# Score groups of a sparse-attention kernel in one software pipeline over five periods, and the head mask as eight GpSimd instructions

## The edit

The order by slots is replaced by a period for each group, in which every engine works on up to five groups of different age: the scores of the group two ahead are formed, the eight largest of the next group found, the current group's three guesses counted and corrected, the previous group's exact threshold, masks, transposes and value products done, and the group before that divided. All three counts are signs on ScalarE; VectorE no longer counts, and its last pass is cut in two, with a guess between. The buffers of the search (`cur`, `lo`, `hi`, `slope`, `nb`, `bal`) get one copy per group.

q times the head mask is eight GpSimd `tensor_scalar` instructions, one a head, in place of one `tensor_tensor`. Three GpSimd additions per pair go: the embedding's bias and the residual with the projection's bias are now matmuls that accumulate into the same PSUM banks (`residA`, `residB` and a GpSimd copy `h0oA`, `h0oB` of the transposed h). The flag of missed rows is read by VectorE from PSUM in place of a ScalarE copy, and `rows` has 6 wider matmuls in place of 19. Of the programs of ScalarE and TensorE (the last blocks but one of the diff and the last one) only kept and added lines are shown.

```diff
-            def q_masked(k, g, after=True):
+            def q_masked(k, g):
 
                 pool.wait_ge(qk_ok, GROUPS * k + g + 1)
-                if after:
+                if positive(GROUPS * k + g):
                     pool.wait_ge(calm, GROUPS * k + g)
-                pool.tensor_tensor(qm[:], qk[:, 0, 0:TOK].unsqueeze(1).broadcast_to([128, GH, TOK]),
-                                   hmask[:, :].unsqueeze(2).broadcast_to([128, GH, TOK]), ALU.mult).then_inc(qm_ok, 1)
+                pool.sem_inc(passed, 1)
+                for h in range(GH):
+                    ins = pool.tensor_scalar(qm[:, h, :], qk[:, 0, 0:TOK], hmask[:, h:h + 1], None, ALU.mult)
+                ins.then_inc(qm_ok, 1)
+
+            def keep_h0t(k):
+
+                pool.wait_ge(h0t_ok, 2 * k + 2)
+                if positive(k):
+                    pool.wait_ge(att_ok, 2 * k)
+                pool.sem_inc(passed, 1)
+                pool.tensor_copy(h0oA[:], h0tA[:])
+                pool.tensor_copy(h0oB[:], h0tB[:]).then_inc(h0o_ok, 1)
+
+            def lnA(k):
+                pool.wait_ge(lnA_stats, k + 1)
+                pool.sem_inc(passed, 1)
...
+            def period(k, kk, g):
+                if g == 1:
+                    if pair_ok(kk + 1):
+                        ln2(k + 1)
+                    if pair_ok(kk):
+                        keep_h0t(k)
+                if g == 2 and pair_ok(kk - 1):
+                    lnA(k - 1)
+                if is_group(kk, g, 2):
+                    q_masked(*group_at(k, g, 2))
+                if g == 1:
+                    if pair_ok(kk + 2):
+                        ln1(k + 2)
+                    if pair_ok(kk - 2):
+                        scatter(k - 2)
+
...
                                                   op0=ALU.mult, op1=ALU.add))
                 need(v)
                 dve.sem_inc(guess_ok, 1)
-                return v
-
-            def counted(k, g, nth, t0):
-
-                dve.wait_ge(cnt_ok, 2 * (GROUPS * k + g) + nth)
-                return tick(dve.tensor_scalar(cur[:, 1, t0:TILES], bal[:, t0:TILES], -0.5, TOK / 2, ALU.mult, ALU.add))
-
-            def counts(g, v, tiles):
-
-                need(v)
-                for t in range(tiles):
-                    R = rows_of(t)
-                    if t > 1:
-                        need(v - 1)
-                    v = tick(dve.tensor_scalar(junk[0:R, t % 2, :], S[0:R, g, t, 0:TOK], cur[0:R, 0, t:t + 1], None, ALU.is_ge,
-                                               ALU.add, accum_out=cur[0:R, 1, t:t + 1]))
-                return v
-
-            def next_guess(v, newton):
-
-                need(v)
-                tick(dve.tensor_scalar(many[:], cur[:, 1, :], AIM, None, ALU.is_gt))
-                tick(dve.tensor_scalar(few[:], cur[:, 1, :], AIM, None, ALU.is_le))
-                v = tick(dve.tensor_scalar(off[:], cur[:, 1, :], AIM, None, ALU.subtract))
-                need(v)
+
+            def next_guess(k, g, nth):
+
...
+            def smallest_kept(g, tiles, done):
+
+                first, last = tiles[0], tiles[-1]
...
+            kept = [0, 0]
+
+            def period(k, kk, g):
+                if g == 0:
+                    kept[:] = 0, 0
+                if is_group(kk, g, -2):
+                    divided(*group_at(k, g, -2))
+                if is_group(kk, g, -1):
+                    done = {}
+                    smallest_kept(group_at(k, g, -1)[1], range(0, HALF_TILES), done)
+                if is_group(kk, g):
+                    next_guess(k, g, 1)
+                if is_group(kk, g, -1):
+                    kept[0] = threshold(smallest_kept(group_at(k, g, -1)[1], range(HALF_TILES, TILES), done))
+                if is_group(kk, g, 1):
+                    dve.wait_ge(s_evac, n_of(*group_at(k, g, 1), 0) + 1)
+                    dve.sem_inc(calm, 1)
+                    for j in range(SLOTS):
+                        kept[1] = maxima(*group_at(k, g, 1), j)
+                if is_group(kk, g):
+                    next_guess(k, g, 2)
+                if is_group(kk, g, 1):
+                    first_guess(group_at(k, g, 1)[1], kept[1])
+                if is_group(kk, g, -1):
+                    repair(*group_at(k, g, -1), kept[0])
+                    dve.wait_ge(e_ok, group_ok(*group_at(k, g, -1)))
+                    dve.sem_inc(passed, 1)
+                    masks(group_at(k, g, -1)[1])
+                if is_group(kk, g):
+                    next_guess(k, g, 3)
+                if g == 0:
+                    if pair_ok(kk - 2):
+                        gate_mix(k - 2)
+                    if pair_ok(kk + 1):
+                        dve.wait_ge(y_evac, 2 * (k + 1) + 2)
+                        dve.sem_inc(passed, 1)
+                        ln(h0, st2, mv2, ln2_stats)
+                if g == 1:
+                    if pair_ok(kk - 1):
+                        dve.wait_ge(att_ok, 2 * (k - 1) + 2)
+                        dve.sem_inc(passed, 1)
+                        ln(att, stA, mvA, lnA_stats)
+                    if pair_ok(kk - 2):
+                        place(k - 2, kk - 2)
+                    if pair_ok(kk + 2):
+                        ln1(k + 2)
+                if g == 2 and pair_ok(kk - 1):
                     gate_top(k - 1)
-                if g == 2 and j == 0 and pair_ok(kk - 1):
...
-            def signs_of(k, g, nth, t0):
-
-                act.wait_ge(guess_ok, 2 * (GROUPS * k + g) + nth)
+            def signs_of(k, g, nth):
+
+                act.wait_ge(guess_ok, 3 * (GROUPS * k + g) + nth)
                 v = []
-                for t in range(t0, TILES):
+                for t in range(TILES):
                     R = rows_of(t)
...
+            def period(k, kk, g):
+                if g == 0:
                     taken[0] = 0
+                if is_group(kk, g):
+                    signs_of(k, g, 1)
+                if g == 0 and pair_ok(kk - 2):
+                    act.wait_ge(dm_ok, k - 1)
+                    act.activation(e2[:], dm[:], ACT.Exp).then_inc(e2_ok, 1)
+                if g != 1:
+                    if is_group(kk, g, 1):
+                        values(group_at(k, g, 1)[1])
+                    if is_group(kk, g, 2):
+                        prep(*group_at(k, g, 2))
+                if is_group(kk, g, -1):
+                    exps(*group_at(k, g, -1))
+                if is_group(kk, g):
+                    signs_of(k, g, 2)
+                if g == 1:
+                    if pair_ok(kk - 1):
+                        attended(k - 1)
+                    if pair_ok(kk - 2):
+                        placed(k - 2)
+                    if is_group(kk, g, 1):
+                        values(group_at(k, g, 1)[1])
+                    if pair_ok(kk + 1):
+                        transposed(h0tA, h0tB, h0t_ok, (h0o_ok, k + 1) if pair_ok(kk) else None)
+                    if is_group(kk, g, 2):
+                        prep(*group_at(k, g, 2))
+                if g == 0 and pair_ok(kk + 1):
+                    tok1(k + 1, (1,))
+                if g == 2 and pair_ok(kk + 2):
+                    tok1(k + 2, (0,))
+                if is_group(kk, g):
+                    signs_of(k, g, 3)
+                if g == 2 and pair_ok(kk - 1):
                     transposed(h1tA, h1tB, h1t_ok)
                     bank = ma_take()
                     act.activation(lg[:], bank[0:BT, 0:NB * EX].rearrange("p (b e) -> p b e", e=EX),
                                    ACT.Copy).then_inc(lg_ok, 1)
...
+                pe.wait_ge(h0o_ok, k + 1)
                 for im in range(2):
                     bank = ma_wait()
                     for hf in range(2):
                         tok = slice(hf * BT, (hf + 1) * BT)
                         dst = bank[0:BT, hf * EMB:(hf + 1) * EMB]
                         half = slice(64 * im, 64 * im + 64)
+                        own = slice((2 * im + hf) * BT, (2 * im + hf + 1) * BT)
                         pe.matmul(dst, ot[:, im, tok], wpA[:], start=True, stop=False)
-                        ins = pe.matmul(dst, ot[half, 2, tok], wpC[half, :], start=False, stop=True)
-                    ma_done(ins, att_ok, 2 * k + im + 1)
+                        pe.matmul(dst, ot[half, 2, tok], wpC[half, :], start=False, stop=False)
+                        pe.matmul(dst, h0oA[:, own], residA[:], start=False, stop=False)
+                        ins = pe.matmul(dst, h0oB[:, own], residB[:], start=False, stop=True)
...
             def flag(k, g):
 
                 pe.wait_ge(miss_ok, GROUPS * k + g + 1)
-                bank = ma_wait()
-                ma_done(pe.matmul(bank[0:1, 0:TILES + 1], ones_col[:], missed[:], start=True, stop=True), missi_ok, GROUPS * k + g + 1)
-
...
+                if g == 1:
+                    if pair_ok(kk - 1):
                         project(k - 1)
+                    if pair_ok(kk - 2):
+                        rows(k - 2)
```

(145 more changed lines are left out.)

347 lines of the change are left out of this document (114 added, 233 removed).

## The computation

```python
h = layer_norm(layer_norm(patches(x)) @ W + b)            # (64, 196, 192)
q, k, v = split(h @ W_qkv + b_qkv)                        # 12 heads of 16
s = einsum('bhqd,bhkd->bhqk', q, k) * 16 ** -0.5
kth = top_k(s, int(0.4 * 196))[0][..., -1:]
a = softmax(where(s >= kth, s, min_val))
h1 = layernorm(h + (a @ v) @ W_proj + b_proj)
top_vals, top_idx = top_k(h1 @ Wg + bg, 2)
moe = sum over the 2 experts of gate * (relu(h1 @ W1[e] + b1[e]) @ W2[e] + b2[e])
out = layernorm(h1 + moe)
```

## Where the time went without the edit

| | |
|---|---|
| time, median of 3 | 6255.43 us (6253.68 to 6266.69) |
| time of the profiled execution | 6255.95 us |
| its span | 6254.1 us |
| VectorE (DVE) busy | 4417.4 us, 71% |
| TensorE (PE) busy | 4016.9 us, 64% |
| ScalarE (ACT) busy | 2638.7 us, 42% |
| GpSimd (POOL) busy | 1460.8 us, 23% |
| ScalarE signs, L1124 | 1728 instructions, 766.1 us |
| VectorE counts, L713 | 2016 instructions, 694.7 us |
| GpSimd head mask, L548 | 96 instructions, 269.1 us |

### One profiled run, no edit

The page is one execution under the profiler, slowest core; times in us unless marked ns, Lnnn a source line. Parts: engine busy times, 40 slices in busy tenths (PEclk is TensorE's granted clock), DMA queues, the critical chain, the costliest instruction groups (busy, mean ns, idle before and its releaser), DMA issues.

```text
span 6254.1 us, 95531 instructions
## 1 busy us (share of the span) xinstructions
PE 4016.9 (64%) x23960; PEld 3307.0 (53%) x23960; DVE 4417.4 (71%) x20495; ACT 2638.7 (42%) x8255; POOL 1460.8 (23%) x1597
## 2 busy tenths in 40 slices
PE   4666666666665666666656666655548999999200
PEld 3455555555554555555545555544437888888200
DVE  4999989999998998999989998988871111111233
ACT  3554555555554455455545555544431222222111
POOL 2122222222222222222222222222220000000577
PEclk7767666776666666677767676766758999999655
DMA  2011111111111111111111111111002211111233
GB/s 26 11 22 15 18 14 14 16 14 14 20 16 14 15 17 14 14 16 14 14 14 19 16 16 16 14 14 14 6 11 68 60 54 53 54 55 54 74 95 89
DMA packets 733186, 173.99 MB, mean 28 GB/s; under 512 B 625564, under 2 KB 716022, under 8 KB 732896
## 3 DMA queue, kind: packets, MB, share of 16 engines
q1 hardware_dynamic: 707296, 131.24, 11.6%
q0 software_dynamic: 25600, 40.17, 2.4%
HBM read 110.34 MB, written 60.95 MB: 27 GB/s over the span
## 4 chain that ended last, share of the span: by engine, by line
DVE 43%; PE 31%; ACT 11%; issue 6%; POOL 5%; DMA 2%; SPq 1%; DVEq 1%; ACTq 0%; POOLq 0%; another core or an unknown queue 0%
ACT signs L1124 8%; PE psM L1426 6%; DVE junk L713 6%; DVE work L762 5%; DVE work L755 5%; DVE low L768 4%; PE psX L1359 4%; DVE top L680 3%; POOL yg L609 3%; PE psT L1342 3%; PE psS L1327 2%; PE psT L1416 2%; PE psT L1417 2%; DVE st L658 2%; PE psX L1417 2%
## 5 line engine op out<-in xcount | busy, mean ns | idle before, releaser
L1124 ACT ACTIVATE signs<-S,cur 121x196 bf16<-121x196 f32 (+1 forms) x1728 | 766.1, 444 | 862.5 <-DVEq L898 440.2
L1327 PE MATMUL psS<-qk,qm 128*121 128x197 f32 (+1 forms) x2496 | 670.0, 436 | 337.7 <-ACT S L1101 209.3
L1342 PE MATMUL psT<-ident,E 121*98 121x121 f32 (+1 forms) x2496 | 469.8, 344 | 557.8 <-ACT Pt L1135 340.6
L1327 PEld LDWEIGHTS psS<-qk,qm 128*121 128x121 f32 (+1 forms) x2496 | 584.7, 252 | 433.7 <-ACT S L1101 252.8
L713 DVE TENSOR_SCALAR_CACHE_REDUCE junk<-S,cur 121x196 bf16<-121x196 f32 (+1 forms) x2016 | 694.7, 412 | 11.4 <-DVE cur L744 11.4
L1342 PEld LDWEIGHTS psT<-ident,E 121*98 121x98 f32 (+1 forms) x2496 | 334.9, 162 | 686.1 <-issue 536.0
L762 DVE SCALAR_TENSOR_TENSOR work<-work,S 121x196 f32<-121x196 f32 (+1 forms) x1248 | 586.2, 470 | 0.0
L609 POOL DMA_INDIRECT yg<-moe_out,slot_c x256 | 255.2, 997 | 1228.6 <-DMA moe_out<-my 1140.4
L1426 PE MATMUL psM<-w,mh 128*128 128x192 f32 x2544 | 534.5, 332 | 1.5
L548 POOL TENSOR_TENSOR qm<-qk,hmask 128x1568 f32<-128x1568 f32 x96 | 269.1, 2803 | 1065.1 <-DVEq L895 532.0
L1101 ACT ACTIVATE S<-psS 121x394 f32<-121x394 f32 (+1 forms) x672 | 310.3, 473 | 442.2 <-PE psS L1327 439.1
(11 more groups left out here) (250 smaller groups left out, 8538.7 us busy)
## 6 DMA issues: line engine op xcount, KB each, us to landing
xt<-in_x_dram SPq DMA_DIRECT2D x384, 98.0 KB
xin<-moe_in SPq DMA_DIRECT2D x106, 192.0 KB, 2.4
moe_out<-my SPq DMA_DIRECT2D x106, 192.0 KB, 2.0
moe_res<-h SPq DMA_DIRECT2D x32, 294.0 KB
res<-moe_res SPq DMA_DIRECT2D x32, 294.0 KB
out_dram<-res SPq DMA_DIRECT2D x128, 73.5 KB
w<-in_L_ffn_W_dram SPq DMA_DIRECT2D x16, 576.0 KB
w1A<-in_L_ffn_W_dram SPq DMA_DIRECT2D x16, 384.0 KB
```

Of the source, the lines that this page charges most:

```text
L1124: act.activation(signs[0:R, t % 2, :], S[0:R, g, t, 0:TOK], ACT.Sign, bias=cur[0:R, 0, t:t + 1], scale=-1.0, accum_out=bal[0:R, t:t + 1]). ...
L1327: ins = pe.matmul(psS[jj % 2][0:R, i, :], qm[:].rearrange("p h n -> p (h n)")[:, t * TR:t * TR + R], qk[:, 1, :], start=True, stop=True)
L1342: ins = pe.transpose(psP[j % 2][0:BT, i, f, 0:R], E[0:R, t, f * BT:(f + 1) * BT], ident[0:R, 0:R])
```

## Forecast, written ahead of the run

VectorE was taken to bound the attention stage, then a loop through three engines, 44 us a group instead of 46.9. 96 x 3 us = 290 us saved, less about 60 us for filling and draining, gave 6,020 us, range 5,600 to 6,280.

## On the chip

The edit cost 3.7% of the run time.

The changed kernel takes 6488.49 us (median, 6484.64 to 6496.48), the kernel before 6259.15 us in the runs beside it: a ratio of 1.0367, interval 1.0349 to 1.0385. It is 229 us slower where 6,020 us was forecast.

What follows compares the result with a forecast made beforehand.

Steps and rivals of the forecast that it cites:

- VectorE loses about 7 us of counts a group, ScalarE can hold 9 us more: Attention stage: 21 counting instructions a group leave VectorE, about 7 us; ScalarE's idle time holds the 21 signs, 9 us.
- A loop through three engines closes and eats most of it: Third signs, seven rounds, value products, then VectorE to its next second guess: about 41 us, limiting the gain.
- The way named as the strongest to the other side: All waits add up in every period: 49 us a period, kernel near 6,500 us; slower by over 0.2% had chance 0.18.
- The mean is 44 us or a little less, where it was 46.9: Mean time of a group's period in the attention stage, saving 3 us for each of 96 groups, 290 us.
- VectorE's old bound: Attention stage before the change: VectorE sets the time, busy 455.66 of 500 us, with 46.9 us a group.
- The embedding's 7.14 us of matmuls are worth 4 us: In periods with a patch embedding, its matmuls stand behind the flag and ahead of the third signs, adding 4 us.
- The rest of the loop: Seven TensorE rounds, 11 us; value products, some 3 us; VectorE from division to next second guess, some 22 us.
- The two-tensor mask instructions become single ones, worth 1 to 2 us a group with three GpSimd additions gone: On GpSimd, single-tensor mask products and three fewer additions per pair may give 1 to 2 us a group.
- The routing transposes cost 4 us in the last period: In the last period of a pair, the routing transposes add 4 us more to the loop.
- About 60 us for filling a longer pipeline: Filling and draining the longer pipeline takes about 60 us off the 290 us saved.

## Looking back

### Why the prediction was wrong

The prediction said 6,020 us and the kernel took 6488.49, 229 us more than before. The main cause of the measured outcome: the new order makes a period one serial loop through ScalarE, TensorE and VectorE, and puts the whole patch embedding into it in two of three periods. ScalarE ends the second signs (its count of the scores above the second guess), normalises the patches, waits for TensorE to transpose and multiply them, copies the result, and only then begins the third signs, 15.3 us later. With the embedding alone spread over the period, no work added or left out, the kernel took 6034.37 us, 454 us less, and 0.9647 of the kernel before.

The head mask is the second cause. The kernel before with the eight mask instructions alone took 6356.95 us, 102 us more; the changed kernel with the one instruction of before took 6379.71 us, still 125 us more than the kernel before. The two parts add up to 227 of the 229 us.

Point by point:

- *VectorE loses about 7 us of counts a group, ScalarE can hold 9 us more.* Right: VectorE lost 824 us of busy time, 8.6 us for each of the 96 groups, and ScalarE gained 850 us, 8.9 a group. VectorE's busy share of a stretch inside the stage fell from 456 to 348 of 500 us, ScalarE's rose from 260 to 343, and with the embedding spread it was 374 in a faster kernel.
- *A loop through three engines closes and eats most of it.* Right in kind. The division of a group, which opens VectorE's period, waited 196 us for the value products in 30 groups, 37 us in 32 groups before. The way named as the strongest to the other side, periods of 49 us and 6,500 us, is what happened: the mean is 146.8 / 3 = 48.9 us.
- *The mean is 44 us or a little less, where it was 46.9.* This is where the forecast went wrong: the loop was taken to be shorter than VectorE's old bound. The terms given were 41 us for the loop, 4 more for the embedding in two periods, and 4 more for the routing, (41 + 45 + 49) / 3 = 45 us, rounded down to 44; and the parts of the loop, 5.8 us of third signs, 11 of rounds (transposes and scores in turn), 3 of value products and 22 of VectorE, add up to 41.8. Taken as they stand, they leave 1.1 us a group and some 6,210 us, still a gain. Measured were 45.0, 49.1 and 52.7 us, 2.9 to 3.3 us more than even these parts give.
- *The embedding's 7.14 us of matmuls are worth 4 us.* This is the step that failed most: the term that was mis-sized. With the embedding the third signs started 30.9 and 32.4 us after the division, and 24.2 and 23.6 us with it spread: 6.7 and 8.8 us instead of 4. The 454 us are 7.1 us for each of the 64 embeddings. The chain holds more than the matmuls: ScalarE's normalisation, the transposes and their copies. And the matmuls were longer: two bias matmuls per embedding, which the change adds to the same PSUM banks, take 0.9 us each, and the 24 records behind them ran at half clock, 8.2 us, 9.9 us in all. Without the bias matmuls (their term left out of the sum) the kernel took 6286.92 us, 202 us less, where their own length is worth 118. With the same number of bias matmuls over 98 rows instead of one it took 6339.5 us, 149 us less; in these two kernels the records behind the bias ran at a higher clock.
- *The rest of the loop.* The rounds and the value products took less than their price. In the first period of a pair 10.9 us pass from the end of the third signs to the next division, where the sum had 14; in the last, with the routing, 16.0, where it had 18. VectorE's part, from the division to the guess that the third signs wait for, was 24 us and not 22, even with the embedding spread.
- *The two-tensor mask instructions become single ones, worth 1 to 2 us a group with three GpSimd additions gone.* Wrong in sign for the mask. Eight instructions took 6.0 to 6.6 us, one had taken 2.8. With the one instruction back alone the changed kernel took 109 us less; in the middle period of a pair, priced at 41 us and measured at 45.0, this is 3.2 us, a term that the sum did not have. What the three additions gave was not measured alone.
- *The routing transposes cost 4 us in the last period.* Right in size: TensorE first waits 6.7 us for ScalarE's copies, which stand behind the third signs, and 3.8 us lie between the end of the third signs and the first round there (2593.4 to 2597.2). But moving them behind the rounds bought 12 us in all (6476.71 us), since the next period's first signs then started later: a piece of the loop, not of one place.
- *About 60 us for filling a longer pipeline.* Too much in this sum: 6.9 us x 32 = 221 of the 229 us are in the periods, which leaves some 8 us. The first division does come 58 us later (201.9 against 143.9), but the first and last periods are shorter than the steady ones.

Open: how far the two effects that were measured alone, the bias matmuls and the mask, would still count once the embedding is spread. Their gains were measured in the changed kernel and need not add.

### What to carry to other kernels

When work is taken off the busiest engine by a deeper pipeline, write down the longest cycle of waits of one period, each instruction between two dependent steps on an in-order engine included, before counting the relief: here 8.6 us of VectorE a group were saved, and the period grew from 46.6 to 48.9 us. A block that waits for another engine belongs where its wait is covered, in pieces, not whole between two steps of the loop: spread, it gave back 454 us. And a piece moved along a closed loop gains little, here 12 us; it has to move off it. Where a change has two parts, each put back alone tells which one costs.

### What the runs showed of the hardware

Bias matmuls of one row held TensorE's clock down. In the changed kernel the embedding, after 14.45 us of idle TensorE, ran at a mean granted clock of 0.51 (1.2 GHz, the lower of its two levels, is 0.50) almost to its end; with the same number of matmuls over 98 rows the stretch had 0.73 to 0.77, the second 12 records took 2.11 us instead of 4.00. Over the steady pairs the medians are 4.0 to 4.2 us with one row, 2.1 to 2.6 us with 98 rows and 2.3 to 2.5 us with the bias matmuls left out. It is a delay and no bar: with the embedding spread and the one-row matmuls kept, the second 12 took 2.19 us. The Trainium skill, "TensorE: Matmul & The Clock Gate", Part 1, says that the default state is throttled and that activity releases the throttle. The traces agree with both halves (0.51 after the idle stretch, 1.00 in the second half of the embedding with 98 rows). That the same number of matmuls brings the rise later with one row than with 98 rests on the two kernels here, that differ in this alone.

Eight one-input instructions on GpSimd were dearer than one with two inputs: 0.79 us for each 128x196, 6.0 us for the eight, against 2.80 us for the 128x1568 `tensor_tensor`. The Trainium skill, "GPSIMD Engine Reference", 4.1 Engine selection, has two-input operations about half as fast as VectorE's and one-input ones near line rate. Here one input is the dearer form, 3.8 ns an element (6.0 us / 1,568) against 1.8, and the measurement decides. A start cost of each instruction is not enough for it: a `tensor_scalar` over 98x4 took 0.20 us. The same operation over 98x192 with two scalars took 0.50 us; whether the partitions or the form makes the difference was not tried.

Both forms disturb VectorE. Its 13 masks, which read two tensors, took 4.42 us alone and 5.45 us beside the eight, where every second one lasted 0.58 instead of 0.41 us. Beside the one two-input instruction of 2.91 us they took 6.97 us, and a single one of them lasted 2.96 us. The Trainium skill, "Advanced Engine Details and Errata", GPSIMD Details, has GpSimd and VectorE share a read and a write interface, with conflicts for VectorE instructions that have two SBUF inputs; the mask that lasted as long as the GpSimd instruction beside it agrees with that.
